# Reordering the MLP slot of a software-pipelined transformer layer: variance, residual base and high parts

## The diff under test

On GpSimd the deviations of x1 (slot 4) move ahead of the low part of the unit before, and those of the coming x (slot 6) ahead of hb. On ScalarE the normalisation of the second half moves from slot 4 to slot 5, behind the SiLU of unit 5. On VectorE the high and low part of u2T's first half move between gu and hid of unit 5; `m_h` is split into `m_u`, which waits for mean and variance only, and `m_h(m, q)` for one half, and gu and hid of unit 6 come between the two halves. On TensorE the first two chunks of the MLP do their high-operand matmuls for both banks first, and the two low ones behind.

```diff
-            def a_f1(c, s, i):
+            def a_f1(s, i):
                 q, j = i // FC, i % FC
                 if j == 0:
                     pe.wait_ge(u2hi, 2 * s + q + 1)
                     pe.wait_ge(u2lo, 2 * s + q + 1)
-                if c is not None and i == 0:
-                    pe.wait_ge(silu_done, 2 * ALLU * c + MLP_SLOT)
-                if c is not None and i == 1:
-                    pe.wait_ge(gu_ready, 2 * UNITS * c + MLP_SLOT)
-                if i >= 2:
-                    pe.wait_ge(gelu_done, 2 * FC * s + i - 1)
+                pe.wait_ge(gelu_done, 2 * FC * s + i - 1)
                 product((psA, psB)[i % 2][:, :], f1_h[:, j, :], f1_l[:, j, :], u2T_h[:, q, :],
                         u2T_l[:, q, :]).then_inc(f1_ps, 1)
+
+            def a_f1_pair(c, s):
+
+                pe.wait_ge(u2hi, 2 * s + 1)
+                for j, bank in enumerate((psA, psB)):
+                    if c is not None and j == 0:
+                        pe.wait_ge(silu_done, 2 * ALLU * c + MLP_SLOT)
+                    if c is not None and j == 1:
+                        pe.wait_ge(gu_ready, 2 * UNITS * c + MLP_SLOT)
+                    pe.matmul(bank[:, :], f1_h[:, j, :], u2T_h[:, 0, :], start=True, stop=False)
+                    pe.matmul(bank[:, :], f1_l[:, j, :], u2T_h[:, 0, :], start=False, stop=False)
+                pe.wait_ge(u2lo, 2 * s + 1)
+                for j, bank in enumerate((psA, psB)):
+                    pe.matmul(bank[:, :], f1_h[:, j, :], u2T_l[:, 0, :], start=False, stop=True).then_inc(f1_ps, 1)
...
                         for i in range(2 * FC + 2):
-                            if i < 2 * FC:
-                                a_f1(c, s, i)
+                            if i == 0:
+                                a_f1_pair(c, s)
+                            elif 2 <= i < 2 * FC:
+                                a_f1(s, i)
...
                         c_hi(c, n)
-                    if s is not None and n == 4:
+                    if s is not None and n == 5:
                         a_norm2(s)
...
                 for n in range(2 * ALLU + 2):
+                    if s is not None and n == 4:
+                        inv_std("x1", s)
                     if c is not None and 1 <= n <= 2 * ALLU:
                         c_lo(c, n - 1)
-                    if s is not None and n == 4:
-                        inv_std("x1", s)
+                    if m is not None and n == MLP_SLOT and c is not None:
+                        inv_std("x", m)
                     if p is not None and n == MLP_SLOT and c is not None:
                         p_hb(s, p, 0)
                         p_hb(s, p, 1)
-                    if m is not None and n == MLP_SLOT and c is not None:
-                        inv_std("x", m)
...
-            def m_h(m):
-
-                dve.wait_ge(rstd_done["x"], m + 1)
+            def m_u(m):
+
+                dve.wait_ge(mv_done["x"], m + 1)
                 for q in range(2):
                     for t in range(TILES):
                         k = q * TILES + t
                         last = dve.scalar_tensor_tensor(out=u[:, q, t, :], in0=xa[:, q, t, :], scalar=mv["x"][:, k, 0:1],
                                                         in1=modr[:, ROW_CA, seq(m, q), :], op0=ALU.subtract, op1=ALU.mult)
                     last.then_inc(u_ready, 1)
+
+            def m_h(m, q):
+
+                dve.wait_ge(rstd_done["x"], m + 1)
                 dve.wait_ge(hb_ready, 2 * m)
-                for q in range(2):
-                    dve.wait_ge(u_ready, 2 * m + q + 1 - 1)
-                    for t in range(TILES):
-                        k = q * TILES + t
-                        last = dve.scalar_tensor_tensor(out=h[:, q, t, :], in0=u[:, q, t, :], scalar=rstd["x"][:, k:k + 1],
-                                                        in1=modr[:, ROW_SA, seq(m, q), :], op0=ALU.mult, op1=ALU.add)
-                    last.then_inc(h_ready, 1)
+                dve.wait_ge(u_ready, 2 * m + q)
+                for t in range(TILES):
+                    k = q * TILES + t
+                    last = dve.scalar_tensor_tensor(out=h[:, q, t, :], in0=u[:, q, t, :], scalar=rstd["x"][:, k:k + 1],
+                                                    in1=modr[:, ROW_SA, seq(m, q), :], op0=ALU.mult, op1=ALU.add)
+                last.then_inc(h_ready, 1)
...
                                 aggregate("x", m)
-                                m_h(m)
+                                m_u(m)
+                                m_h(m, 0)
...
+                    if s is not None and n == 5:
+                        a_u2hi(s, 0)
+                        a_u2lo(s, 0)
                     if c is not None and 1 <= n < 2 * ALLU:
                         c_hidden(c, n)
+                    if m is not None and n == MLP_SLOT and c is not None:
+                        m_h(m, 1)
...
                     if s is not None and n == 5:
-                        a_u2hi(s, 0)
-                        a_u2lo(s, 0)
                         a_u2hi(s, 1)
                         a_u2lo(s, 1)
```

## The computation

```python
h = _layernorm(x) * (1 + ca) + sa
# attention reference, on h:
x_norm = _layer_norm(x, ln1_w, ln1_b)
Q, K = elu(linear(x_norm, q)) + 1, elu(linear(x_norm, k)) + 1;  V = linear(x_norm, v)
attn = _causal_linear_attn(Q, K, V)                  # running sums over the rows
x = x + _linear(attn, o_w, o_b)
h = _layer_norm(x, ln2_w, ln2_b)
h = jax.nn.gelu(_linear(h, f1_w, f1_b), approximate=False)
x = x + _linear(h, f2_w, f2_b)                       # the MLP
# behind it: x = x + ga * attention;  h = _layernorm(x) * (1 + cb) + sb
# out = x + gb * moe(h), with silu(h @ w1) * (h @ w3) weighted by the routing, times w2
```

## The kernel as it stood

| | before |
|---|---|
| median of 3 | 719.08 us (717.61 to 720.57) |
| profiled execution | 719.62 us, span 717.3 us |
| TensorE busy | 638.9 us, 89% of the span |
| VectorE busy | 543.5 us, 76% |
| ScalarE busy | 377.0 us, 53% |
| GpSimd busy | 360.6 us, 50% |
| granted TensorE clock, mean | 0.951 |
| chain that ended last | TensorE 39%, VectorE 27%, GpSimd 14%, issue 12%, ScalarE 5% |

### Its profile

The page is one execution under the profiler, slowest core; times in us unless marked ns, Lnnn a source line. Parts: engine busy times, 40 slices in busy tenths (PEclk is TensorE's granted clock), DMA queues, the critical chain, the costliest instruction groups (busy, mean ns, idle before and its releaser), DMA issues.

```text
span 717.3 us, 9351 instructions
## 1 busy us (share of the span) xinstructions
PE 638.9 (89%) x2952; PEld 452.0 (63%) x2952; DVE 543.5 (76%) x1635; ACT 377.0 (53%) x645; POOL 360.6 (50%) x358
## 2 busy tenths in 40 slices
PE   5769699889998999889998999989999998998995
PEld 3546566566766667566665667556666665676674
DVE  7866677799768988789877998689863987178553
ACT  2537546454565554663565544754566543563553
POOL 3488334645464454645445555644445544354553
PEclk9659789999999999999999999999999999899998
DMA  8020200000300012000300003000200001000100
GB/s 245 12 58 10 80 1 0 1 0 16 104 0 1 15 45 60 0 1 15 104 0 1 15 10 95 0 1 15 74 1 1 15 28 48 0 1 15 45 15 16
DMA packets 29648, 20.92 MB, mean 29 GB/s; under 512 B 2144, under 2 KB 27680, under 8 KB 29600
## 3 DMA queue, kind: packets, MB, share of 16 engines
q1 hardware_dynamic: 29600, 20.33, 9.2%
HBM read 11.93 MB, written 4.19 MB: 22 GB/s over the span
## 4 chain that ended last, share of the span: by engine, by line
PE 39%; DVE 27%; POOL 14%; issue 12%; ACT 5%; POOLq 0%; DVEq 0%; ACTq 0%
PE psAB L320 5%; PE psAB L322 4%; PE psAB L321 4%; POOL hid_l L870 4%; DVE u L985 4%; POOL rstd_x L830 3%; DVE gu L1160 3%; DVE hid L1169 3%; PE psR L420 3%; PE psCY L320 3%; PE psCY L507 2%; POOL hb L851 2%; DVE un L965 2%; PE psCY L321 2%; PE psCY L322 2%
## 5 line engine op out<-in xcount | busy, mean ns | idle before, releaser
L870 POOL TENSOR_TENSOR hid_l<-hid,hid_h 128x512 fp32r<-128x512 f32 x144 | 187.2, 1300 | 276.6 <-ACT hid_h L728 276.0
L1160 DVE TENSOR_TENSOR gu<-psAB,g 128x512 f32<-128x512 f32 x128 | 87.8, 686 | 66.8 <-ACT g L721 55.3
L728 ACT ACTIVATE hid_h<-hid 128x512 fp32r<-128x512 f32 x144 | 90.4, 628 | 81.0 <-DVE hid L1169 73.4
L721 ACT ACTIVATE g<-psAB 128x512 f32<-128x512 f32 x128 | 75.7, 592 | 102.6 <-PE psAB L322 101.5
L320 PE MATMUL psAB<-h_h,w_h 128*128 128x512 f32 x256 | 113.9, 445 | 12.6 <-DVE gu L1160 12.6
L322 PE MATMUL psAB<-h_l,w_h 128*128 128x512 f32 x256 | 102.3, 400 | 0.0
L321 PE MATMUL psAB<-h_h,w_l 128*128 128x512 f32 x256 | 101.8, 398 | 0.0
L1169 DVE TENSOR_TENSOR hid<-psCY,gu 128x512 f32<-128x512 f32 x128 | 87.7, 685 | 8.8 <-PE psCY L507 6.4
L320 PEld LDWEIGHTS psAB<-h_h,w_h 128*128 128x128 f32 x256 | 48.7, 190 | 36.2 <-DVE gu L1160 19.3
L320 PE MATMUL psCY<-hid_h,w_h 128*128 128x512 f32 x144 | 61.3, 426 | 9.2 <-POOL hid_l L870 8.4
L507 PE MATMUL psCY<-combT,sel 128*128 128x512 f32 x128 | 58.6, 458 | 7.0 <-DVE hid L1169 4.8
(11 more groups left out here) (222 smaller groups left out, 1255.3 us busy)
## 6 DMA issues: line engine op xcount, KB each, us to landing
xa<-in_x SPq DMA_DIRECT2D x16, 256.0 KB, 3.7
xb<-in_x SPq DMA_DIRECT2D x16, 256.0 KB, 4.2
Xo<-X SPq DMA_DIRECT2D x8, 512.0 KB, 3.4
out<-o SPq DMA_DIRECT2D x16, 256.0 KB, 2.3
X<-in_w1T SPq DMA_DIRECT2D x1, 512.0 KB, 5.0
Xo<-in_w3T SPq DMA_DIRECT2D x1, 512.0 KB, 5.8
gu<-in_w2T SPq DMA_DIRECT2D x1, 512.0 KB, 6.1
y<-in_sel SPq DMA_DIRECT2D x1, 512.0 KB, 5.8
```

Source lines behind the costliest of these rows:

```text
L721: act.activation(g[:, n % 2, :], psA[:, :], ACT.Silu).then_inc(silu_done, 1)
L728: act.activation(hid_h[rows, n % 3, :], hid[rows, n % 3, :], ACT.Copy).then_inc(hid_hi, 1)
L870: pool.tensor_tensor(hid_l[:, n % 3, :], hid[:, n % 3, :], hid_h[:, n % 3, :].bitcast(F32), ALU.subtract).then_inc(hid_lo, 1)
L1160: dve.tensor_tensor(gu[:, n % 2, :], psB[:, :], g[:, n % 2, :], ALU.mult).then_inc(gu_ready, 1)
```

## On the chip

Change in run time: -2.3%.

The changed kernel takes 702.19 us in the median of four runs (700.81 to 703.38), against 719.34 us for the kernel before, also in the median of four: a ratio of 0.9765, 95% interval 0.9745 to 0.9784, or about 17 us less. The profiled execution took 700.81 us, span 698.9 us.

The account below looks back on a forecast made before the run. The prediction took each steady MLP slot to end on VectorE, with TensorE waiting for unit 6. Gain: (2.3 + 0.6) x 5 = 14.5 us, plus about 1.5, less 3, gives 13 us: 706 us, range 700 to 714.

Parts of the forecast that it names:

- main cause: Steady MLP slot, VectorE: u needs only the mean and fills the 5.21 us wait for the reciprocal standard deviation.
- the product of unit 6 comes about 3 us earlier, and the stretch behind y2 shortens by 2.3 us: Steady MLP slot: product about 3 us earlier; TensorE can use its 2.15 us, the chain behind perhaps 2.3.
- the first half of h at 0.81 us an instruction: VectorE beside GpSimd's xg: four instructions as slow as u's, 6.44 / 8 each, ending near 300.8, ahead of the SiLU.
- the deviation comes ahead of hb: GpSimd, slot 6: deviation before hb, first half of h waiting for hb until about 297.6; no separate gain given.
- the front of the MLP slot gives 0.6 us: Steady iterations: SiLU of unit 5 leaves the normalisation's path with its 0.58 us; GELU starts at most about 0.6 us earlier.
- the front gives 1.5 us in the last two iterations: Front of the MLP slot, last two iterations: about 1.5 us of gain, added to the steady sum.
- 3 us taken off for other waits: Whole kernel: 3 us subtracted from the summed gain for what other waits swallow.
- The way to a slower kernel: GpSimd's passes starve u and first half of h; unit 6 follows 1 us later, 724 us; slower given chance 0.04.

Follow-up runs that it names:

- the slot-6 part alone: Kernel before plus only: u ahead of the deviations, h in halves with unit 6 between, deviations of x ahead of hb; 706.42 us, ratio 0.9806.

## Looking back

### Why the prediction was right, and which of its steps missed

The forecast was 706 us, in a range of 700 to 714; the kernel takes 702.2 us. The direction and the main cause were right, and the size was 4 us too small. The working holds one wrong price (the first half of h), one part of the change that costs time (the deviation ahead of hb) and a deduction of 3 us that was not needed. In what follows, the steady period is divided by two marks: y2, ScalarE's scaling of the MLP's output, and X, VectorE's addition of that output and xg behind it.

**Main cause.** In the kernel before, VectorE did the scaling of the coming x (u) and its shift (h) ahead of the expert unit (unit 6) for which TensorE was standing 2.15 us. It waited 5.21 us for a deviation that u, (x - mean) * (1 + ca), does not need, and then ran u against GpSimd's work. With u in that waiting time and the expert unit between the halves of h, and nothing else changed but the order of deviations and hb on GpSimd, the kernel took 706.42 us against 720.02, that is, 13.6 of the 17 us. The steady period fell from 81.68 to 79.17 us.

**What did it within that part.** It is the place of u and h on VectorE, not the earlier variance. With only the deviation computed ahead of hb the kernel took 715.76 us against 720.02, and its steady period fell by only 0.38 us. Placing the unit between the halves is worth 1.00 us a period: with both halves ahead of it the period was 79.43 instead of 78.43 us in the traces.

**Step: the product of unit 6 comes about 3 us earlier, and the stretch behind y2 shortens by 2.3 us.** The second half is right: the stretch from y2 to X fell from 11.17 to 8.92 us, by 2.25 us, and TensorE's 2.15 us of waiting went. But the product of unit 6 is not where I put it, right behind its SiLU. It starts at 296.18, 1.44 us behind the SiLU's end (294.14 + 0.60), and against y2 it comes 2.25 us earlier (5.00 us behind it instead of 7.25), not 3. That the forecast of the stretch came out all the same is in part luck. With the product right behind its SiLU, as in the kernel with the deviation put back behind hb, the stretch fell to 8.35 us, by 2.8 us.

**Step: the first half of h at 0.81 us an instruction.** Wrong. The four took 5.30 us, 1.32 us each. I had averaged u's 6.44 us over its eight instructions, but only four of them had run beside GpSimd's four passes of xg. The timeline of the kernel before shows it, with these eight two by two and GpSimd's passes below them:

```profile
297.23 0.61 DVE L985 SCALAR_TENSOR_TENSOR u<-xa,mv_x,modr 128x128 f32<-128x128 f32 x2 [5.21 <-POOL rstd_x L830]
297.76 2.73 DVE L985 SCALAR_TENSOR_TENSOR u<-xa,mv_x,modr 128x128 f32<-128x128 f32 x2
300.41 2.73 DVE L985 SCALAR_TENSOR_TENSOR u<-xa,mv_x,modr 128x128 f32<-128x128 f32 x2
303.06 0.60 DVE L985 SCALAR_TENSOR_TENSOR u<-xa,mv_x,modr 128x128 f32<-128x128 f32 x2
...
297.60 1.38 POOL L855 TENSOR_TENSOR xg<-x,modr 128x512 f32<-128x512 f32 x1
299.06 1.28 POOL L861 TENSOR_TENSOR xg<-xg,xb 128x512 f32<-128x512 f32 x1
300.30 1.34 POOL L855 TENSOR_TENSOR xg<-x,modr 128x512 f32<-128x512 f32 x1
301.72 1.27 POOL L861 TENSOR_TENSOR xg<-xg,xb 128x512 f32<-128x512 f32 x1
```

Two instructions of u take 0.6 us before the passes and 0.6 us behind them, and 2.73 us beside them. The rate is one VectorE instruction for each GpSimd instruction. With the four passes cut into sixteen small ones, the same four h instructions took 1.88 us. The Trainium skill, page "SBUF — State Buffer", section "SBUF: two separate sides", states that a VectorE instruction with two SBUF inputs and a GpSimd instruction that reads SBUF compete for a shared pair of ports, that the one that starts first holds it for its whole instruction, and that the other "fully blocks". By that rule, this kernel's traces agree: each of the four h instructions of the changed kernel lasts 1.30 to 1.44 us beside GpSimd passes of 1.27 to 1.33 us.

**Step: the deviation comes ahead of hb.** I gave this part no price of its own and did not think that it could do harm. Beside the other edits it costs time. With this part taken back alone, the kernel took 697.82 us against 720.02, a ratio of 0.9693 (0.9673 to 0.9714), below the 0.9765 of the whole change; the steady period was 77.81 us, 0.62 us shorter. The first half of h needs both hb and the deviation, and GpSimd is through with both at the same point in either order. But with hb last, h becomes ready as GpSimd's xg passes begin and is held behind each of the four (5.30 us). With the deviation last, GpSimd has one small instruction left that h does not need; h starts 0.38 us ahead of the passes, gets two instructions through unhindered (0.35 us each), and takes 3.27 us.

**Step: the front of the MLP slot gives 0.6 us.** Nearly right: 0.74 us a period on top of what u, h and the deviation in slot 6 give. By itself the stretch from X to the next y2 shortened by 1.0 us (70.51 to 69.51). But the stretch from y2 to X is 0.3 us longer than with the slot-6 part alone (8.92 and 8.60 us), since it ends with GpSimd's passes and those did not move up as far. Without the high-parts-first pair of chunks the period was 78.67 us, so the pair gives 0.24 us. The other 0.5 us belongs to the three reorderings left, which were not tried one by one. The trace points to the SiLU of unit 5 (0.58 us), which no longer stands behind the normalisation, as I had argued: ScalarE's gapless way from the start of the normalisation to the first GELU fell from 6.01 to 5.51 us.

**Step: the front gives 1.5 us in the last two iterations.** Too small: 1.08 and 1.97 us, 3.05 us together. In the last one of the kernel before, TensorE had stood idle 0.99 us before the first chunk and then ran at the lower level of its clock, 1.2 GHz (granted 0.50 in the 4 us from 612). There matmuls last 0.63 instead of 0.39 us, and TensorE, not ScalarE, holds the first GELU. The pair of chunks is not what shortens this last iteration: without it the iteration took 77.57 us, with it 77.61 us. Which of the other reorderings does was not tried.

**Step: 3 us taken off for other waits.** This was the term that missed by most: without it the forecast would have been 16 us of gain, against 17 measured. The three plain steady iterations give 3.24 to 3.26 us each at the end of their routing, as at the start of X, so nothing is swallowed there. Of the two special ones, the one with s = 1 gives only 1.55 us, 1.7 us less; the next one makes up 1.2 us of that. With s = 1 VectorE does 4.7 us of one-time gate work right behind the second half of h, TensorE runs dry, and its clock falls (granted 0.60 and 0.55 in the 8 us from 141; in the kernel before it fell there to 0.72 for 6 us and was back at 1.00 behind them). The one with s = 2 gives 4.45 us. These rows are stretches of the trace (us; busy us and instructions of PE, PEld, DVE, ACT, POOL; granted clock; DMA), first of the kernel before and then of the changed one:

```profile
220.00:224.00 4.00, 1.83 (x6) 0.99 (x5) 3.97 (x13) 0.78 (x1) 0.13 (x1) 0.96 0.00 0
224.00:228.00 4.00, 4.00 (x17) 3.36 (x15) 1.57 (x4) 2.27 (x4) 1.28 (x1) 0.61 0.00 0
```

```profile
215.00:219.00 4.00, 4.00 (x15) 2.39 (x14) 3.96 (x5) 2.08 (x3) 2.61 (x3) 1.00 0.00 0
219.00:223.00 4.00, 3.75 (x21) 2.85 (x21) 3.83 (x10) 2.91 (x5) 1.95 (x2) 1.00 0.00 0
```

Before the change, TensorE's wait for unit 6 (2.17 us here) was followed by a granted clock of 0.61, and this iteration was 1.2 us longer than the next (82.88 and 81.7 us). Without the wait the clock stays at 1.00, and the 1.2 us go as well. The wait alone does not decide it: with only the deviation computed earlier, TensorE still waited 1.77 us there and the clock stayed at 1.00, and in the kernel before the same wait brought no drop in the three iterations behind this one. Why, the traces do not show.

**The way to a slower kernel.** I had named GpSimd's passes holding up u and the first half of h. The hold-up is real for the first half of h, but it ends with GpSimd's last xg at 296.12 in the changed kernel; u ran clear of those passes in 2.24 us. Before, h as a whole began only behind that pass, so the first half could not push unit 6 later than it had been.

### What to carry to other kernels

When an engine waits for a value, look which of the instructions behind the wait need it, and move the rest into the gap; bringing the value forward alone mostly moved the time from the wait into the contention (5.21 to 2.73 us of wait, 6.44 to 8.52 us of work). Price a VectorE instruction with two SBUF inputs beside GpSimd by the number of elementwise GpSimd instructions in its way, not by an average over a group that is only partly contended. Of two prerequisites that end together, let that one be last behind which the other engine has a short instruction left, not its longest stretch; this rests on the one case here.

### What the runs showed of the hardware

- Four h instructions of 128x128 took 5.30 us beside four GpSimd passes of 128x512, 1.88 us beside passes of 128x128, and 1.13 us in the second half of h, with GpSimd idle for all but the last 0.3 us. GpSimd's own passes took 1.27 to 1.39 us beside VectorE's instructions and 1.26 to 1.29 us without: in these traces it is VectorE that pays.
- GpSimd's power instruction (128x8, 1.74 us) held nobody up: all eight u instructions ran in 2.24 us beside it and its two small neighbours. So not every busy GpSimd is in VectorE's way.
- Cutting GpSimd's passes in four cost about 40%: 7.4 us for sixteen instructions, about half of them beside VectorE's, and 5.3 us for the same elements in four. One pass cut in four with no h beside it took 1.72 us instead of 1.27.
